# Field and square sums in 64 by 64 TensorE tiles, formed ahead of the far and near sums

### What does this kernel compute?

```python
for W in (W0, W1):
    prev = x.shape[1]
    z = jnp.einsum('bhd,bmd->bhmd', inputs, x).reshape(b, n * prev, k)
    x = jnp.einsum('bpd,pj->bjd', z, W)
    res.append(x)
out = jnp.sum(jnp.concatenate(res, axis=1), axis=-1)
...
h = jnp.concatenate([z, dense_ctx], axis=1)
h = jnp.maximum(h @ W_top1 + b_top1, 0.0)
h = jnp.maximum(h @ W_top2 + b_top2, 0.0)
y = h @ W_top3
```

### What was edited?

- The wide sums form in 64 by 64 tiles of TensorE (two row halves by two column halves) instead of 128 by 64 ones. The two row halves go to banks 2 and 3 of PSUM, columns 256 to 511; the far sums take columns 0 to 255 of both banks.
- TensorE forms the wide sums first, as soon as the blocks are there, then the far ones (with a semaphore of their own for the far products) and then the near ones. VectorE forms the far products ahead of the near ones.
- The far sums are copied after the fields and squares. ScalarE copies the fields of the first two chunks, VectorE those of the others.
- In the contraction, squares come first, then fields, then far sums. A tower step goes ahead of the contraction in every turn, and `LATE` goes from 7 to 6. At the end the context matmuls go ahead of the last `add_parts`.

`parts_of(c)` yields one part, the whole chunk.

```diff
+        WIDE_COL = BANK // 2
-        far_bank = psum[:, 2, :].rearrange("p (x h) -> p h x", h=HALF)
-        wide_bank = psum[:, 3, :].rearrange("p (x r f) -> p r f x", r=F // F4, f=F4)
+        far_bank = psum[:, 2:4, 0:WIDE_COL].rearrange("p b (x h) -> p h b x", h=HALF)
+        wide_bank = psum[:, 2:4, WIDE_COL:BANK].rearrange("p r (n q k f) -> p k f n r q", q=TWO, k=F // F4, f=F4)
...
-        LATE = 7
+        LATE = 6
+        FIELDS_BY_ACT = 2
...
             def save_far(c):
...
                 dve.wait_ge(far_formed, c + 1)
-                nc.vector.tensor_copy(chunk_of(far_t, c), far_bank).then_inc(far_saved, 1)
-                dve.wait_ge(wide_formed, c + 1)
-                for side in range(QPC):
-                    for k in range(F // F4):
-                        last = nc.vector.tensor_copy(
-                            chunk_of(field_t, c)[k * F:(k + 1) * F, :, side * X // 2:(side + 1) * X // 2],
-                            wide_bank[side * SIDE:side * SIDE + F, k, :, :])
-                last.then_inc(fields_saved, 1)
+                if c >= FIELDS_BY_ACT:
+                    for side in range(QPC):
+                        fields = side_of(chunk_of(field_t, c), side)
+                        for k in range(F // F4):
+                            last = nc.vector.tensor_copy(fields[k * F:(k + 1) * F],
+                                                         wide_bank[side * SIDE:side * SIDE + F, k])
+                    last.then_inc(fields_saved, 1)
+
+                dve.wait_ge(squares_saved, c + 1)
+                if c < FIELDS_BY_ACT:
+                    dve.wait_ge(fields_saved, c + 1)
+                nc.vector.tensor_copy(chunk_of(far_t, c).rearrange("p h (b x) -> p h b x", b=2), far_bank
+                                      ).then_inc(far_saved, 1)
...
+                for part, first, end in parts_of(c):
+                    pe.wait_ge(blocks_ready, part + 1)
+                    if c and not first:
+                        pe.wait_ge(fields_saved, c)
+                        pe.wait_ge(squares_saved, c)
+                        pe.wait_ge(far_saved, c)
+                    for g in range(first, end):
+                        n, side = divmod(g, QPC)
                         for r, own in enumerate(halves):
+                            mm(psum[halves[side], 2 + r, WIDE_COL + n * SIDE:WIDE_COL + (n + 1) * SIDE],
+                               stems[own, slot, g, :],
+                               blocks[own, slot, g, r * TWO:(r + 1) * TWO, :].rearrange("p q h -> p (q h)"),
+                               start=True, stop=True, tile_position=(own.start, halves[side].start))
+                    pe.wait_ge(far_products_ready, part + 1)
+                    for g in range(first, end):
+                        bank, n = divmod(g, QUAD)
+                        for half, columns in enumerate(halves):
+                            other = slice((1 - half) * HALF, (2 - half) * HALF)
+                            last = mm(psum[columns, 2 + bank, n * SQ:(n + 1) * SQ],
+                                      pairs[:, slot, g, NEAR + half * SQ:NEAR + (half + 1) * SQ],
+                                      blocks[:, slot, g, :, other], start=True, stop=True)
...
+                    pe.wait_ge(products_ready, part + 1)
...
                 add, sums, tower = TURNS[c]
                 if add is not None:
                     add_parts(add)
-                if tower and tower[1]:
+                if tower:
                     tower_step(tower[1], tower[0])
                 for n, step in sums:
                     sum_chunks(n, (step,))
-                if tower and not tower[1]:
-                    tower_step(0, tower[0])
                 form_chunk(c)
             add_parts(NA - 2)
             sum_chunks(NA - 1)
-            add_parts(NA - 1)
-
             pe.wait_ge(y_saved, T - 1)
             for m in range(M1):
                 mm(last_h1[m], top1_ctx[:, m * P:(m + 1) * P], dense_t[:, T - 1, :],
                    start=m % (M1 // 2) == 0, stop=False, skip_group_check=True)
+            add_parts(NA - 1)
```

More of the change, by code:

```diff
@@ L131, in build, with side_of @@
         psum = ctx.enter_context(nc.psum_tensor("psum", [P, 8, BANK], FP32))
+        WIDE_COL = BANK // 2
         near_bank = [psum[:, n, :].rearrange("p (g q h) -> p h g q", q=TWO, h=F) for n in range(2)]
-        far_bank = psum[:, 2, :].rearrange("p (x h) -> p h x", h=HALF)
-        wide_bank = psum[:, 3, :].rearrange("p (x r f) -> p r f x", r=F // F4, f=F4)
+        far_bank = psum[:, 2:4, 0:WIDE_COL].rearrange("p b (x h) -> p h b x", h=HALF)
+        wide_bank = psum[:, 2:4, WIDE_COL:BANK].rearrange("p r (n q k f) -> p k f n r q", q=TWO, k=F // F4, f=F4)
+        def side_of(sums, side):
+            return sums.rearrange("p f (n s r q) -> p s f n r q", s=QPC, r=2, q=TWO)[:, side]
         ps_parts = psum[:, 4, 0:2 * J].rearrange("p (k j) -> p k j", k=2)
@@ L186, in build @@
         blocks_ready = sem("blocks_ready")
+        far_products_ready = sem("far_products_ready")
         products_ready = sem("products_ready")
@@ L210, in build @@
         far_formed = sem("far_formed")
-        wide_formed = sem("wide_formed")
         near_formed = sem("near_formed")
@@ L252, in build, with parts_of @@
         }
-        LATE = 7
+        LATE = 6
+        FIELDS_BY_ACT = 2
+        def parts_of(c):
+            return [(c, 0, GC)]
         def v_bank(n):
@@ L421, in add_moved, with turn_rows @@
                 nc.vector.tensor_tensor(v, v, psum[:, v_bank(NEAR_AT + k), :], ALU.add).then_inc(v_added, 1)
-            def turn_rows(c):
+            def turn_rows(c, first, end):
                 dve.wait_ge(gathered[c % CT], (c // CT + 1) * GC * 16)
-                if c >= SLOTS:
+                if c >= SLOTS and not first:
                     dve.wait_ge(products_ready, c - SLOTS + 1)
@@ L429, in turn_rows, with form_products @@
                     dve.wait_ge(near_formed, c - SLOTS + 1)
[L430 to L444, removed]
+                own = rows[:, c % CT, first * D:end * D]
+                nc.vector.transpose(stems[:, c % SLOTS, first:end, 0:F], own).then_inc(stems_ready, 1)
+                nc.vector.transpose(turned[c % SLOTS][:, first * F:end * F], own).then_inc(rows_turned, 1)
+            def form_products(c, n, first, end):
+                dve.wait_ge(rows_turned, n + 1)
+                dve.wait_ge(stems_ready, n + 1)
+                own = pairs[:, c % SLOTS, first:end, :]
+                by_quarter = turned[c % SLOTS][:, first * F:end * F].rearrange("p (g u f) -> p g u f", u=4, f=F4)
+                fields = stems[:, c % SLOTS, first:end, 0:F].rearrange("p g (u f) -> p g u f", u=4)
+                shape = [P, end - first, F4, F4]
                 for half in range(2):
@@ L450, in form_products, with prepare @@
                         fields[:, :, 2 * half + 1, :].unsqueeze(2).to_broadcast(shape), ALU.mult)
+                last.then_inc(far_products_ready, 1)
+                for s in range(1, F4):
+                    m, start = F4 - s, near_row(s, 0, 0)
+                    last = nc.vector.tensor_tensor(own[:, :, start:start + 4 * m].rearrange("p g (u i) -> p g u i", u=4),
+                                                   by_quarter[:, :, :, 0:m], fields[:, :, :, s:F4], ALU.mult)
                 last.then_inc(products_ready, 1)
+            def prepare(c):
+                for n, first, end in parts_of(c):
+                    turn_rows(c, first, end)
+                    form_products(c, n, first, end)
             def save_far(c):
@@ L457, in save_far @@
                 dve.wait_ge(far_formed, c + 1)
-                nc.vector.tensor_copy(chunk_of(far_t, c), far_bank).then_inc(far_saved, 1)
-                dve.wait_ge(wide_formed, c + 1)
-                for side in range(QPC):
-                    for k in range(F // F4):
-                        last = nc.vector.tensor_copy(
-                            chunk_of(field_t, c)[k * F:(k + 1) * F, :, side * X // 2:(side + 1) * X // 2],
-                            wide_bank[side * SIDE:side * SIDE + F, k, :, :])
-                last.then_inc(fields_saved, 1)
-            turn_rows(0)
-            form_products(0)
+                if c >= FIELDS_BY_ACT:
[10 more added lines that the diff above has]
+                                      ).then_inc(far_saved, 1)
+            prepare(0)
             dve.wait_ge(near_cleared, 1)
@@ L474, in _ @@
             form_moved_near_squares().then_inc(moved_near_ready, 1)
-            turn_rows(1)
-            form_products(1)
+            prepare(1)
             dve.wait_ge(left_saved, F // 2 * 3 // 4)
@@ L485, in _ @@
             save_far(0)
-            turn_rows(2)
-            form_products(2)
+            prepare(2)
             save_far(1)
@@ L493, in _ @@
                     save_far(c - 1)
-                turn_rows(c)
-                form_products(c)
+                prepare(c)
                 if c < LATE:
```

(82 more changed lines are left out.)

### Where does the old version spend its time?

How to read it: one execution, slowest core, us unless ns; L and a number is a source line. 1 busy time by engine, 2 the same in 40 slices (tenths; PEclk the granted TensorE clock), 3 DMA queues, 4 the chain that set the end, 5 groups by cost and what they waited for, 6 DMA issues and landing times.

```text
span 193.3 us, 7990 instructions
## 1 busy us (share of the span) xinstructions
PE 179.6 (93%) x3438; PEld 153.7 (80%) x3438; DVE 134.8 (70%) x445; ACT 117.1 (61%) x321; POOL 127.8 (66%) x150
## 2 busy tenths in 40 slices
PE   1799999964799999999999999999999999999895
PEld 1455555353688999999999899999999999998794
DVE  6620799999999999996839673929691929596200
ACT  2236787975380978794739562919580947585521
POOL 2877788788777777777777777777777777710000
PEclk9999999999669999999999999999999999999978
DMA  4999200000000000000000100100011100000000
GB/s 134 271 239 247 57 10 12 17 7 15 11 16 15 17 17 17 17 16 14 17 17 15 22 14 17 15 16 14 17 17 17 19 15 15 17 12 3 3 3 0
DMA packets 12487, 6.95 MB, mean 36 GB/s; under 512 B 3346, under 2 KB 12178, under 8 KB 12452
## 3 DMA queue, kind: packets, MB, share of 16 engines
q1 hardware_dynamic: 8356, 4.33, 9.8%
q0 software_dynamic: 4096, 2.11, 6.4%
HBM read 6.43 MB, written 0.00 MB: 33 GB/s over the span
## 4 chain that ended last, share of the span: by engine, by line
PE 69%; DVE 17%; DMA 4%; POOL 4%; ACT 3%; issue 3%; DVEq 0%
PE psum L639 67%; DVE moved_near L388 6%; DMA rows<-in_rows,idx 4%; POOL rows L304 4%; PE psum L685 2%; DVE moved_far L364 2%; DVE pairs L442 2%; DVE moved_far L376 1%; DVE pairs L447 1%; ACT w_sb L532 1%; DVE w_sb L462 1%; ACT blocks L518 1%; DVE stems L430 1%; ACT near_first L539 1%; DVE moved_square L411 1%
## 5 line engine op out<-in xcount | busy, mean ns | idle before, releaser
L304 POOL DMA_INDIRECT rows<-in_rows,idx x128 | 126.6, 989 | 41.4 <-issue 38.7
L639 PE MATMUL psum<-blocks,pairs 64*64 64x64 f32 (+1 forms) x1536 | 37.5, 226 | 3.1 <-DVE w_space L458 2.7
L639 PEld LDWEIGHTS psum<-blocks,pairs 64*64 64x64 f32 (+1 forms) x1536 | 34.0, 139 | 8.0 <-issue 7.0
L518 ACT COPY blocks<-stems 32x256 f32<-32x256 f32 x64 | 25.5, 399 | 0.6
L639 PE MATMUL psum<-w_rest,w_sb 128*128 128x400 f32 x64 | 23.6, 533 | 1.0 <-DVE w_rest L331 1.0
L442 DVE TENSOR_TENSOR pairs<-psum,stems 128x224 f32<-128x224 f32 (+6 forms) x112 | 23.9, 283 | 0.5
L532 ACT COPY left_space<-psum 32x128 f32<-32x128 f32 x64 | 16.5, 258 | 10.1 <-PE psum L639 9.4
L639 PEld LDWEIGHTS psum<-w_rest,w_sb 128*128 128x128 f32 x64 | 12.9, 204 | 11.5 <-issue 2.5
L532 ACT COPY w_sb<-psum 32x128 f32<-32x128 f32 x64 | 16.5, 258 | 7.8 <-PE psum L639 7.1
L447 DVE TENSOR_TENSOR pairs<-psum,stems 128x512 f32<-128x512 f32 x32 | 20.5, 681 | 0.0
L639 PE MATMUL psum<-left_space,top 128*128 128x128 f32 (+1 forms) x144 | 20.2, 296 | 0.2 <-ACT left_space L631 0.2
(11 more groups left out here) (81 smaller groups left out, 226.0 us busy)
## 6 DMA issues: line engine op xcount, KB each, us to landing
w_sb<-in_L_rec_W SPq DMA_DIRECT2D x4, 512.0 KB, 7.1
rows<-in_rows,idx POOLq DMA_INDIRECT x128, 2.4
top<-in_W_top SPq DMA_DIRECT2D x2, 512.0 KB
w_space<-in_L_rec_W SPq DMA_DIRECT2D x2, 256.0 KB, 3.4
w_sb<-in_L_rec_W SPq DMA_DIRECT2D x4, 128.0 KB, 6.4
ids_sb<-in_ids SPq DMA_DIRECT2D x1, 64.0 KB, 1.8
dense<-in_dense_ctx SPq DMA_DIRECT2D x1, 32.0 KB, 4.1
top_ctx<-in_W_top SPq DMA_DIRECT2D x1, 32.0 KB
```

The lines of the kernel that those rows point to most:

```text
L304: pool.indirect_dma_start(rows[:, c % CT, j * D:(j + 1) * D], None, table, bass.IndirectOffsetOnAxis(idx[:, g:g + 1], 0)).then_inc(gathere ...
L518: last = nc.scalar.copy(blocks[own, slot, :, q, :], fields[own, :, :])
L639: return nc.tensor.matmul(*args, **kw)
```

### What were the times without the change?

| | before |
|---|---|
| median of 3 runs | 195.29 us (193.78 to 195.32) |
| profiled execution, its own time | 195.11 us |
| span of its profile | 193.3 us |
| TensorE matmul busy | 179.6 us (93%) |
| VectorE busy | 134.8 us (70%) |
| ScalarE busy | 117.1 us (61%) |
| GpSimd busy | 127.8 us (66%) |
| mean granted TensorE clock | 0.973 |

### What happened to the run time?

Change in run time: +1.8%.

| | before | after |
|---|---|---|
| median | 194.53 us (193.75 to 195.32, 4 runs) | 197.68 us (197.6 to 199.4, 4 runs) |
| ratio after to before | | 1.0183, 95% interval 1.0103 to 1.0262 |
| span of the profiled execution | 193.3 us | 195.8 us |
| its own time | 195.11 us | 197.6 us |
| TensorE matmul busy | 179.6 us | 177.8 us |

All ratios compare fast runs alone, so slow ones (one of the kernel before at 296.55 us, a few of the experiments' longest) are in the medians and not in the ratios.

The account below looks back on a forecast made before the run. TensorE's chain and the gathers were taken as limits almost on top of each other, leaving only the last chunk to gain: 1.1 us earlier start plus 0.5 us shorter wide matmuls, about 1.6 us, giving 193.6 us (range 191.5 to 196.3).

Parts of the forecast that it names:

- counted copies: Whole kernel: far and near matmuls, copies and gathers stay as many as before; no cost was set for copies.
- What is saved before the last chunk turns into waiting for gathers: Chunks before the last: time saved on TensorE becomes waiting for gathers; only the last chunk's 1.6 us counts.
- the 174.4 us of the forecast: Last chunk: wide matmuls start at 174.4 us instead of the far ones at 175.55 us, 1.1 us earlier.
- The end of the gathers: GpSimd's gathers, issued until 169.0 us without other waits, last rows transposed at 171.9 us: their end does not move.
- The gain of the tiles: Wide matmuls, all 16 chunks: 17.7 us falls to 9.7 us at 19 ns each, about 0.5 us a chunk.
- 0.5 us less for its forming: Last chunk: shorter wide matmuls take another 0.5 us off, on top of the 1.1 us earlier start.
- The move of the context matmuls: Kernel's end: context matmuls ahead of an addition swap one short wait for another and give nothing.
- The lower clock that the prediction feared: 15 us after the last rows: TensorE, waiting for gathers, gets a lower clock, costing 2 to 4 us; about 196.5 us.

### Why was the prediction wrong?

The prediction was 193.6 us, 1.6 us or about 1% less than the 195.3 us known of the kernel before; measured were 197.68 us against 194.53 us for the kernel before, 1.8% slower.

**The main cause was left out: a wait in the setup.** The prediction counted copies, found as many as before, and put their cost at nothing. That step failed: it did not follow who makes them and what is queued behind them. The change gives the fields of the first two chunks to ScalarE and lets VectorE copy the far sums last, after ScalarE's copies of fields and squares of the same chunk. ScalarE comes to the second chunk's fields only after blocks, squares, near sums and two copies of weights, and ends at 57.65 us. VectorE's program stands idle for 6.16 us there, and the eight additions of weights behind the wait hold the banks that TensorE's transposes need; TensorE's idle time there is followed by a lower granted clock (0.76 between 60 and 70 us, 1.00 in the kernel before), and the third chunk forms 2.62 us later than in the kernel before. With only the second chunk's field copies given back to VectorE the kernel took 193.78 us, ratio 0.9962 (0.9919 to 1.0005) to the kernel before. With these copies left on ScalarE and only four of the additions put ahead of the wait it took 194.04 us. In both, TensorE was granted 1.00 from 60 to 70 us. By the medians each undoes the whole loss: 3.9 and 3.6 us of the changed kernel's time, more than the 3.15 us by which it was slower. Ahead of the tower, where the clock does not yet differ, the profiles say a little less: the last contraction ends at 182.97 us in the kernel before, at 187.12 us in the changed one, and at 183.58 us with the field copies given back, so the wait explains 3.54 of 4.15 us. That 193.78 us is near the 193.6 us of the forecast is luck: the kernel is then not clearly faster than before, and its last chunk starts at 175.39 us and not at 174.4 us. The far copy cannot simply drop that wait, since far sums and fields now share PSUM banks. The Trainium skill, page "PSUM — Partial Sum Buffer", section "PSUM bank collisions raise a hardware error", says that accesses of two engines to one bank in the same partitions at once raise an error; no run here shows that.

**"What is saved before the last chunk turns into waiting for gathers" failed.** In the kernel before, TensorE reached the last chunk 0.40 us ahead of its products, and the last rows were transposed at 171.93 us, right when they had landed (171.84 us). So the gathers really were about to be the limit, and the prediction reasoned from there that only the last chunk matters. That holds only if TensorE gets earlier. It got later: the last rows landed at 169.82 us and were transposed 6.1 us after that, and the last chunk formed at 178.92 us and not at the 174.4 us of the forecast (which is 0.5 us early even for the kernel before, where ScalarE began with this chunk only at 172.83 us and ended its blocks at 174.87 us). A delay of the setup then goes to the end, since TensorE has hardly any idle time behind the setup to absorb it. The end of the gathers, which the forecast held fixed, moved as well, by 2.0 us in the changed kernel; why is not shown. With both edits (field copies given back, far sums formed ahead of the wide ones) the last rows landed at 170.69 us, the last chunk formed at 173.65 us without idle time ahead of it, and the kernel took 193.43 us.

**The gain of the tiles was mis-sized.** The forecast was 0.5 us a chunk, 8.0 us in all, by the 19 ns of the near matmuls. The wide ones came to 24 ns each (12.2 us over 512), a saving of 5.5 us, and the far ones beside them went from 18.0 to 19.3 us. Of the 0.36 us that the wide group lost in a chunk (1.05 to 0.69 us), 0.26 us did not arrive, about 0.19 us of it through the two more changes of tile form: contraction and far matmuls use 128 rows, wide and near ones 64, and the new order goes to and fro between them. One chunk with the contraction ahead of it took 6.55 us before and 6.45 us after. With the far sums formed ahead of the wide ones, so that like stands by like, it took 6.26 us. The Trainium skill, page "TensorEngine Tiling (Array Packing)", section "Key Properties", says that changing the tiling mode drains TensorE. By that rule every border between forms has a price, and the trace agrees: the next group starts about 0.07 us ahead of the modelled end of the one before, where groups of one form overlap by about 0.17 us. With so little gained a chunk there is little to pay back the setup with: between the chunks 6 and 15 the delay against the kernel before fell only from 4.76 to 3.37 us.

**The last chunk got longer, not shorter.** The prediction had 0.5 us less for its forming. But the contraction behind it now begins with the squares, which ScalarE copies in eight pieces, where it began with the far sums, one copy. The pieces (timeline of the changed kernel):

```profile
181.00 2.14 ACT L556 COPY left_space<-psum 32x128 f32<-32x128 f32 x8 [1.59 <-PE psum L677]
```

They end at 183.14 us, and TensorE, idle for 0.81 us before that, starts with the squares at 183.36 us. The profile names no engine for this idle time; but with the field copies given back to VectorE, too, the squares are copied until 179.60 us and TensorE starts with them at 179.75 us, and with the far sums first it is 182.00 and 182.14 us. From the start of the last chunk's forming to the end of its contraction it took 8.20 us (178.92 to 187.12 us) instead of 7.42 us (175.55 to 182.97 us). An order with the far sums first in the contraction was not run.

**Smaller losses at chunks 3 and 6.** Chunk 3 now waits for all copies of chunk 2 before its first matmul: 0.39 us for VectorE's copy of the far sums, and 1.30 us where the second chunk's field copies were given back. At chunk 6 VectorE now copies the sums of chunk 5 ahead of its transposes, and these start at 90.03 us instead of 81.28 us; TensorE waits 0.88 us for ScalarE's blocks, and the delay against the kernel before grows from 3.91 to 4.76 us. That the changed waits and the changed `LATE` do this is read from the order in the diff and the traces; neither was run by itself.

**What held.** The move of the context matmuls gave nothing, as forecast: the wait for ScalarE ahead of the tower was 0.49 us before and is 0.46 us now. The lower clock that the prediction feared was not the cause where it was feared: in its profile the changed kernel was granted 1.00 in every window from 70 us to the end. The forecast put 2 to 4 us on it; where it came, in the tower of the kernel before, the 32 matmul records took 5.47 us against 3.84 us at full clock. It did play a part in the setup, as a follower of the wait.

### What carries over to other kernels?

When a copy moves to another engine, don't count copies but read both engines' programs at that point: what does the old owner now wait for, and what that others need stands behind that wait? Put work that feeds the limiting engine ahead of a wait that it doesn't depend on. And when matmuls are cut into smaller tiles, keep groups of one tile form together, or the borders take back part of what the tiles gave (here about 0.19 of 0.36 us a chunk).

### What did the runs show of the hardware that was not expected?

TensorE's clock in the last 10 us differs between the profiled executions and is worth almost 2 us. The kernel in which VectorE copies the second chunk's fields and the one with four additions ahead of the wait started their last chunks at 175.39 and 175.42 us, and had spans of 192.3 and 194.2 us. In the first, the 32 records of the tower's matmuls and the window from 185 us on (start, length, PE busy, PEld, DVE, ACT, POOL, then the granted clock) read:

```profile
185.69 3.84 PE L676 MATMUL psum<-left_space,top 128*128 128x128 f32 x32 [0.46 <-ACT left_space L582]
...
185.00:195.00 10.00, 4.70 (x39) 3.93 (x38) 0.00 (x0) 2.02 (x6) 0.00 (x0) 1.00 0.00 0
```

and in the second:

```profile
186.00 5.47 PE L678 MATMUL psum<-left_space,top 128*128 128x128 f32 x32 [0.46 <-ACT left_space L583]
...
185.00:195.00 10.00, 6.64 (x40) 5.87 (x40) 0.00 (x0) 2.02 (x6) 0.00 (x0) 0.83 0.00 0
```

The same matmuls took 3.84 us at full clock (2.4 GHz) and 5.47 us with a part of the time at half (1.2 GHz), after the same short waits of TensorE. With the far sums formed first, and with both edits, the tower took 5.46 and 5.47 us as well. The profile of before has the lower clock in its tower (5.47 us) and that of after has not (3.84 us), so the spans (193.3 and 195.8 us) show 2.5 us where the last chunks' starts lie 3.37 us apart and the ends of the contraction 4.15 us. Whoever compares two profiles of such a kernel should compare the clock of the tail first.
